# A node gather of a graph layer: no bound on its indices, and one gather of forty as 128 one-row transfers

## The chip, the core and the metric

One NeuronCore of a Trainium2 chip runs the whole kernel. The metric is the device time in microseconds, the median of several executions. Five engines work side by side: TensorE (PE; its weight loads are PEld), VectorE (DVE), ScalarE (ACT), GpSimd (POOL) and SyncE (SP). Each has a queue of instructions of its own, run in order, and they meet at semaphores only.

## What is computed

One layer of a graph network over 12500 nodes of 64 features and 212500 edges, which are sorted by their destination:

```python
h = maximum(layernorm(x), 0)
msg = relu(concatenate([h[src], edge_attr], axis=1) @ W_pre + b_pre)   # 212500 x 128
z = segment_sum(msg, dst) / maximum(deg, 1)                            # 12500 x 128
out = x + where(deg > 0, relu(z @ W_up + b_up) + h, h)
```

`deg` counts the edges of each destination. All values are float32; `src` and `dst` are int32.

## The kernel before

**Tiles.** The edges are cut into 415 chunks of 512 (`CHUNKS`), each four tiles (`J = 4`) of 128 edges, one edge to a partition. A chunk's input lies in one of ten ring buffers `comb[k]` (128 x 4 x 128): the right 64 columns are the edge attributes, loaded by SP in one transfer (L220), the left 64 the source nodes' features, gathered by POOL with four indirect DMAs, one per tile (L361 to L367), each with a bound on its 128 indices. The table that they read, `h_table`, is the normalized x, which the kernel writes to DRAM at its start; the first ten chunks read x itself.

**Stages of a chunk n.** PE transposes the four tiles (L514, `turn`), ACT copies the result out of PSUM (L448, `chunk`), PE multiplies by `W_pre` (L520, `multiply`), DVE adds the bias and cuts at zero in one maximum (L749), PE sums messages into a window of 64 destinations by a one-hot matrix that DVE made (L530), and DVE adds the window into `acc` (L762, L764). In program order PE does `turn(n)`, `multiply(n - 1)`, `sum_window(n - 2)`. Twice per body a slice of finished nodes is staged by ACT (L453), projected by PE (L537, L538), finished by DVE and stored by SP (L286).

**Loops.** The first 15 chunks (`FIRST`) are unrolled, then 40 loop bodies (`BODIES`) of ten chunks follow, chunk number 10 i + 15 + u for u = 0 to 9, and a tail of 20 edges. On POOL a body is forty gathers (L378 to L386).

**Order and queues.** A ring buffer is free again when PE has transposed its chunk: SP's edge load and POOL's gathers for chunk n wait for the count `turned` to reach n - 9. SP's body has two groups. Each starts with a load of the next 640 x 4 source indices into one of two buffers `src_idx`, for which SP waits until the gathers that used that buffer have landed (L265); five edge loads, a store and two loads for the projection follow (L277, L278, L286). POOL waits for the index load of each group (`idx_in`). PE's `turn` waits for the edge load and the four gathers of its chunk (L511, L512).

Of the kernel before, what the change touches and what calls it, by code (L numbers as in the profile page):

```python
# [5 lines left out]
def gnn_kernel(nc, x, src, dst, edge, W_pre, b_pre, W_up, b_up, out):  # L6
    f32, i32 = mybir.dt.float32, mybir.dt.int32
# [29 lines left out]
    PAIRS = RAW // 2  # L37


    NK = N // P  # L40
    MAIN = NK * P
    REST = N - MAIN
# [29 lines left out]

    dst_steps = dst[0:TAIL0].rearrange("(i e) -> i e", i=STEPS)
    DROWS = STEPS // 16 * 16
    src_steps = src[0:TAIL0].rearrange("(i u p j) -> i p u j", i=STEPS, u=U, p=P)
    edge_chunks = edge[0:TAIL0, :].rearrange("(c p j) f -> c p j f", p=P, j=J)
    x_main = x[0:MAIN, :].rearrange("(p k) f -> p k f", k=NK)
# [4 lines left out]
    with ExitStack() as ctx:  # L82
        def sb(name, shape, dt=f32):
            return ctx.enter_context(nc.sbuf_tensor(name, shape, dt))
# [39 lines left out]

        comb = [sb(f"comb{k}", [P, J, F]) for k in range(RING)]
        src_idx = [sb(f"src_idx{k}", [P, U, J], i32) for k in range(2)]
        onehot = [sb(f"onehot{k}", [P, J, WIN]) for k in range(U)]
        comb_t = [sb(f"comb_t{k}", [F, J, P]) for k in range(2)]
        msg = [sb(f"msg{k}", [P, J, F]) for k in range(2)]
# [50 lines left out]

        edge_in = [sem(f"edge_in{k}") for k in range(RING)]
        h_in = [sem(f"h_in{k}") for k in range(RING)]
        idx_loads_begun, gathers_begun = sem("idx_loads_begun"), sem("gathers_begun")
        turned, evacuated, multiplied = sem("turned"), sem("evacuated"), sem("multiplied")
        msg_ready, onehot_ready, summed, added = sem("msg_ready"), sem("onehot_ready"), sem("summed"), sem("added")
# [21 lines left out]

        def after_loop(e):
            return LOOP_FIN * FIN + e * 2 * NP

        block = ctx.enter_context(nc.Block())

        @block.sync
        def _(sp):
# [73 lines left out]
            def load_more():  # L288
                sp.wait_ge(h_stored, 16 * (len(PIECES) + 1))
                for e in range(EXTRA):  # L290
                    sp.dma_start(more_x[e][:, :, :], nodes_of(x, after_loop(e), NP)).then_inc(more_in, 16)
                    sp.dma_start(more_h[e][:, :, :], nodes_of(h_table, after_loop(e), NP)).then_inc(more_in, 16)

            for i in range(2):
                load_next_idx(LAG + 2 * i, 1, i + 1)
                for u in range(U):
                    load_next_edges(FIRST + RING * i + u, U + u)
                if i == 0:
                    load_more()
                else:  # L300
                    load_part(2 * i - 1, 1)
                load_next_idx(LAG + 2 * i + 1, 0, i + 2)
                for u in range(U):
                    load_next_edges(FIRST + RING * i + U + u, u)
                if i == 0:
                    load_part(0, 0)
                else:
                    store_result(0, 0)
                    load_next_part(2, 0)
            with sp.Fori(2, BODIES) as i:  # L310
                load_next_idx(2 * i + LAG, 1, i + 1)
                for u in range(U):
                    load_next_edges(RING * i + (FIRST + u), U + u)
                store_result(2 * i - 3, 1)
                load_next_part(2 * i - 1, 1)
                load_next_idx(2 * i + (LAG + 1), 0, i + 2)
                for u in range(U):
                    load_next_edges(RING * i + (FIRST + U + u), u)
                store_result(2 * i - 2, 0)
                load_next_part(2 * i, 0)  # L320
            load_next_part(LOOP_FIN - 1, 1)
# [27 lines left out]
        @block.gpsimd  # L349
        def _(pool):  # L350
            pool.memset(ident[:, :], 0.0).then_inc(pool_prep, 1)
            pool.wait_ge(pool_prep, 1)
            pool.affine_select(out=ident[:, :], in_=ident[:, :], compare_op=ALU.not_equal, fill=1.0,
                               base=0, pattern=[[-1, P]], channel_multiplier=1).then_inc(consts_made, 1)
            pool.iota(iota[:, 0:WIN], pattern=[[1, WIN]], base=0, channel_multiplier=0,
                      allow_small_or_imprecise_dtypes=True).then_inc(consts_made, 1)

            pool.iota(base_min[:, :], pattern=[[FIN, STEPS]], base=-(LAG - 1) * FIN, channel_multiplier=0
                      ).then_inc(consts_made, 1)

            def gather(k, table, index):  # L361
                pool.sem_inc(gathers_begun, 1)  # L362
                for j in range(J):
                    pool.indirect_dma_start(  # L364
                        out=comb[k][:, j, 0:D], out_offset=None, in_=table[:, :],
                        in_offset=bass.IndirectOffsetOnAxis(ap=index[:, j:j + 1], axis=0),
                        bounds_check=N - 1).then_inc(h_in[k], 16)  # L367

            for n in range(RAW):
                if n % U == 0:  # L370
                    pool.wait_ge(idx_in[n // U], 16)
                gather(n, x, src_idx[n // U][:, n % U, :])
            pool.wait_ge(h_stored, 16 * (len(PIECES) + 1))
            pool.wait_ge(idx_in[0], 32)
            for n in range(RAW, FIRST):
                pool.wait_ge(turned, n - (RING - 1))
                gather(n % RING, h_table, src_idx[0][:, n % U, :])
            with pool.Fori(0, BODIES) as i:  # L378
                pool.wait_ge(idx_in[1], 16 * i + 32)
                for u in range(U):  # L380
                    pool.wait_ge(turned, RING * i + (FIRST + u - (RING - 1)))  # L381
                    gather(U + u, h_table, src_idx[1][:, u, :])
                pool.wait_ge(idx_in[0], 16 * i + 48)
                for u in range(U):
                    pool.wait_ge(turned, RING * i + (FIRST + U + u - (RING - 1)))  # L385
                    gather(u, h_table, src_idx[0][:, u, :])  # L386
            pool.wait_ge(tail_in, 16 * 4)
            pool.indirect_dma_start(
                out=tail_comb[:, 0:D], out_offset=None, in_=h_table[:, :],
                in_offset=bass.IndirectOffsetOnAxis(ap=tail_src[:, 0:1], axis=0),  # L390
                bounds_check=N - 1).then_inc(tail_h_in, 16)

            pool.wait_ge(flag_ready, 1)
            flag = pool.value_load(n_outside[0:1, 0:1], min_val=0, max_val=FLAG_MAX)
            with pool.If(flag > 0):
                pool.wait_ge(onehot_ready, CHUNKS)
                pool.iota(iota[:, :], pattern=[[1, GN]], base=0, channel_multiplier=0,
                          allow_small_or_imprecise_dtypes=True).then_inc(iota_wide, 1)
                with pool.Fori(0, GT) as t:
                    pool.wait_ge(g_in, 48 * t + 48)  # L400
                    pool.sem_inc(gathers_begun, 1)
                    pool.indirect_dma_start(
                        out=comb[0][0:GE, 0, 0:D], out_offset=None, in_=h_table[:, :],
                        in_offset=bass.IndirectOffsetOnAxis(ap=g_src[:, 0:1], axis=0),
                        bounds_check=N - 1).then_inc(g_h_in, 16)
            with pool.Else():
                pool.nop()

        @block.scalar
        def _(act):  # L410
# [51 lines left out]
                        act.wait_ge(base_turned, 1)  # L462
                    clear(*ZEROINGS[n - ZERO0])
            act.wait_ge(acc_zero, 2 + len(ZEROINGS))
            with act.Fori(0, BODIES) as i:
                for u in range(RING):
                    chunk(RING * i + (FIRST + u), FIRST + u)
                    if u % U == 2:

                        act.wait_ge(added, RING * i + (FIRST + u - 2))  # L470
                        act.wait_ge(deg_added, RING * i + (FIRST + u - 2))
                        stage((2 * i + u // U) * FIN, HALF)
            act.wait_ge(turned, DONE)
            act.activation(comb_t[CHUNKS % 2][:, 0, 0:TAIL], ps_t[CHUNKS % 2][:, 0:TAIL], ACT.Copy).then_inc(evacuated, 1)

# [19 lines left out]
        def _(pe):  # L495
# [11 lines left out]
                                        dst_f[:, u * CHUNK + j:(u + 1) * CHUNK:J], ident[0:STEPS, 0:STEPS])  # L507
                last.then_inc(rel_turned, 1)

            def turn(n, k, uses):  # L510
                pe.wait_ge(edge_in[k], 16 * uses)  # L511
                pe.wait_ge(h_in[k], 16 * J * uses)  # L512
                for j in range(J):
                    last = pe.transpose(ps_t[k % 2][:, j * P:(j + 1) * P], comb[k][:, j, :], ident[:, :])  # L514
                last.then_inc(turned, 1)
# [42 lines left out]
            def body(i):  # L558
                for u in range(RING):
                    n, k = RING * i + (FIRST + u), FIRST + u  # L560

                    turn(n, k % RING, i + (2 if u < U else 3))
                    multiply(n - 1, k - 1)
                    sum_window(n - 2, k - 2)
                    if u % U == 3:
                        pe.wait_ge(staged, 2 * i + (u // U + 1))
                        project(HALF)

            with pe.Fori(0, MIDDLE) as i:
                body(i)  # L570
            pe.wait_ge(out_cols, 1)
            pe.matmul(ps_cnt[0:1, 0:2], ones[:, 0:1], outside[:, :], start=True, stop=False)
# [353 lines left out]
```

## Time and profile before

| | us |
|---|---|
| median of three executions | 2213.7 (2212.64 to 2213.84) |
| the profiled execution | 2214.31 |
| its span, first to last instruction | 2212.3 |
| POOL busy in the span | 1684.5 (76%) |
| PE / DVE / ACT busy | 1451.8 / 970.0 / 324.1 |
| mean granted clock of PE, as a share of full speed | 0.774 |

The busy time of an engine counts its data instructions; register, semaphore and DMA-issuing instructions are not in it. "Idle before" a group is the time in which its engine did nothing just ahead of the group's instructions, put down to what ended it; "issue" is idle time that no other engine ended. A name with a q behind the engine (SPq, POOLq) is an instruction of the engine's queue. A DMA's issue and its landing are two things: the issue is the time that the queue spends on the instruction.

### The profile page before, as it was taken

How to read it: one execution, taken by the hardware profiler on the slowest of the kernel's cores; microseconds unless marked ns; L12 is line 12 of the kernel's file. 1: busy time of each engine (PE TensorE's matmuls, PEld its weight loads, DVE VectorE, ACT ScalarE, POOL GpSimd, SP SyncE). 2: the span in 40 equal slices, each digit the busy share in tenths (PEclk: the TensorE clock that was granted, in tenths of full speed). 3: DMA queues.
4: the chain of work that ended last, by engine and by line, in shares of the span. 5: the costliest groups of instructions: out<-in, count | busy, mean ns of one | idle time of the engine just before them, and what ended most of it. 6: DMA issues, size and time to landing. Idle time of an engine off the chain costs nothing.

```text
span 2212.3 us, 34667 instructions
## 1 busy us (share of the span) xinstructions
PE 1451.8 (66%) x8994; PEld 1400.1 (63%) x8994; DVE 970.0 (44%) x2750; ACT 324.1 (15%) x587; POOL 1684.5 (76%) x1669
## 2 busy tenths in 40 slices
PE   1866666766666666666666666666676766666766
PEld 1866566666666666666656666666566766666666
DVE  6744444444444444444454444444444444444444
ACT  5411111111111111111111111111111111111111
POOL 7777777777777777777777777777777777777775
PEclk9877887777777787777778677777877777777787
DMA  6322322222222232222222223222222222322221
GB/s 181 69 53 56 61 57 53 53 53 53 53 53 53 56 61 57 53 53 53 53 54 54 53 55 60 58 53 53 53 53 53 53 53 55 61 58 53 53 55 21
DMA packets 370160, 127.06 MB, mean 57 GB/s; under 512 B 342209, under 2 KB 342475, under 8 KB 370059
## 3 DMA queue, kind: packets, MB, share of 16 engines
q1 hardware_dynamic: 316990, 72.34, 15.3%
q0 software_dynamic: 53152, 54.51, 13.6%
q8 instruction: 7, 0.11, 0.0%
q14 instruction: 11, 0.09, 0.0%
HBM read 120.30 MB, written 6.40 MB: 57 GB/s over the span
## 4 chain that ended last, share of the span: by engine, by line
POOL 71%; issue 22%; POOLq 3%; DVE 1%; ACT 1%; PE 1%; DMA 1%; DVEq 0%; SPq 0%; ACTq 0%
POOL comb L364 71%; POOLq L364 2%; ACT nodes L425 1%; DVE stats L637 1%; POOLq L362 0%; POOLq L381 0%; POOLq L385 0%; DMA nodes<-in_x_dram 0%; DMA src_idx<-in_src_dram 0%; POOLq L378 0%; PE bank L520 0%; PE bank L530 0%; DMA comb<-h_table,src_idx 0%; PE bank L537 0%; DVE nodes L647 0%
## 5 line engine op out<-in xcount | busy, mean ns | idle before, releaser
L364 POOL DMA_INDIRECT comb<-h_table,src_idx x1620 | 1641.0, 1013 | 494.2 <-issue 493.9
L514 PE MATMUL bank<-ident,comb 128*128 128x128 f32 x1660 | 351.8, 350 | 705.1 <-DMA comb<-h_table,src_idx 695.4
L749 DVE TENSOR_TENSOR msg<-bank,b_neg 128x512 f32<-128x512 f32 x415 | 287.0, 692 | 1100.2 <-PE bank L520 1099.3
L514 PEld LDWEIGHTS bank<-ident,comb 128*128 128x128 f32 x1660 | 231.3, 176 | 753.4 <-issue 543.0
L520 PE MATMUL bank<-w_pre,comb_t 128*128 128x128 f32 x3320 | 644.0, 359 | 26.8 <-ACT comb_t L448 26.5
L520 PEld LDWEIGHTS bank<-w_pre,comb_t 128*128 128x128 f32 x3320 | 603.3, 271 | 28.5 <-issue 24.3
L530 PEld LDWEIGHTS bank<-onehot,msg 128*128 128x128 f32 x3320 | 561.8, 255 | 1.0 <-DVE msg L749 0.9
L530 PE MATMUL bank<-onehot,msg 128*128 128x64 f32 x3320 | 554.6, 326 | 0.5 <-DVE msg L749 0.5
L448 ACT ACTIVATE comb_t<-bank 128x512 f32<-128x512 f32 x415 | 247.6, 597 | 1839.7 <-PE bank L514 1834.7
L759 DVE TENSOR_REDUCE deg_win<-onehot 128x64 f32<-128x256 f32 x415 | 244.6, 589 | 57.9 <-issue 17.0
L742 DVE TENSOR_TENSOR onehot<-iota,rel_cols 128x256 f32<-128x256 f32 x415 | 176.2, 425 | 9.0 <-issue 8.9
L762 DVE TENSOR_TENSOR acc<-acc,bank 128x64 f32 x415 | 89.4, 215 | 33.1 <-PE bank L530 31.6
L764 DVE TENSOR_TENSOR acc<-acc,deg_win 128x64 f32 x415 | 94.2, 227 | 5.0 <-issue 0.5
L537 PE MATMUL bank<-w_up,sums 128*75 128x65 f32 x324 | 53.2, 257 | 2.7 <-ACT sums L453 2.7
L538 PE MATMUL bank<-b_last,sums 128*75 128x65 f32 x324 | 52.2, 253 | 0.0
L364 POOL DMA_INDIRECT comb<-in_x_dram,src_idx x40 | 41.5, 1038 | 14.0 <-issue 13.7
L537 PEld LDWEIGHTS bank<-w_up,sums 128*75 128x75 f32 x324 | 41.7, 174 | 2.8 <-issue 2.8
L538 PEld LDWEIGHTS bank<-b_last,sums 128*75 128x75 f32 x324 | 40.8, 171 | 0.0
L453 ACT ACTIVATE sums<-acc 128x300 f32 (+1 forms) x81 | 36.4, 450 | 4.7 <-DVE acc L860 4.6
L774 DVE SCALAR_TENSOR_TENSOR upd<-bank,deg_inv 75x128 f32<-75x128 f32 (+1 forms) x82 | 23.6, 287 | 2.9
L778 DVE TENSOR_TENSOR res<-upd,xh 75x128 f32<-75x128 f32 x80 | 23.0, 287 | 2.8
L425 ACT ACTIVATE nodes<-nodes,shift,rstd 128x64 f32<-128x64 f32 x68 | 23.0, 425 | 3.2 <-DVE shift L667 3.2
(96 smaller groups left out, 151.3 us busy)
## 6 DMA issues: line engine op xcount, KB each, us to landing
comb<-in_edge_attr_dram SPq DMA_DIRECT2D x415, 128.0 KB, 2.8
comb<-h_table,src_idx POOLq DMA_INDIRECT x1620, 2.5
x_part<-in_x_dram SPq DMA_DIRECT2D x80, 37.5 KB
h_part<-h_table SPq DMA_DIRECT2D x80, 37.5 KB
out_dram<-res SPq DMA_DIRECT2D x80, 37.5 KB
nodes<-in_x_dram SPq DMA_DIRECT2D x3, 768.0 KB, 10.2
h_table<-nodes SPq DMA_DIRECT2D x3, 768.0 KB
src_idx<-in_src_dram SPq DMA_DIRECT2D x83, 10.0 KB
```

The lines of the kernel that those rows point to most:

```text
L364: pool.indirect_dma_start(out=comb[k][:, j, 0:D], out_offset=None, in_=table[:, :], in_offset=bass.IndirectOffsetOnAxis(ap=index[:, j:j + ...
L448: act.activation(comb_t[k % 2][:, :, :], ps_t[k % 2][:, :].rearrange("p (j e) -> p j e", j=J), ACT.Copy).then_inc(evacuated, 1)
L514: last = pe.transpose(ps_t[k % 2][:, j * P:(j + 1) * P], comb[k][:, j, :], ident[:, :])
L520: last = pe.matmul(ps_m[k % 2][:, j * F:(j + 1) * F], comb_t[k % 2][:, j, :], w_pre[:, :], start=True, stop=True)
L530: last = pe.matmul(ps_w[k % 2][:, 0:WIN], msg[k % 2][:, j, :], onehot[k % U][:, j, :], start=(j == 0), stop=(j == J - 1))
L537: pe.matmul(o, sums[:, 0, q, 0:p], w_up[:, :], start=True, stop=False)
L538: last = pe.matmul(o, sums[:, 1, q, 0:p], b_last[:, :], start=False, stop=True)
L742: dve.tensor_tensor(onehot[k % U][:, :, :], iota[:, 0:WIN].unsqueeze(1).broadcast_to([P, J, WIN]), rel.unsqueeze(2).broadcast_to([P, J, WI ...
L749: dve.tensor_tensor(msg[k % 2][:, :, :], ps_m[k % 2][:, :].rearrange("p (j f) -> p j f", j=J), b_neg[:, :].unsqueeze(1).broadcast_to([P, J ...
L759: dve.tensor_reduce(deg_win[:, :], onehot[k % U][:, :, :].rearrange("p j w -> p w j"), AX.X, ALU.add).then_inc(deg_summed, 1)
L762: dve.tensor_tensor(z, z, ps_w[k % 2][:, 0:WIN], ALU.add).then_inc(added, 1)
L764: dve.tensor_tensor(deg, deg, deg_win[:, :], ALU.add).then_inc(deg_added, 1)
```

## The change

First, all indirect DMAs lose their bound (`bounds_check=None`). Second, in bodies 1 to 39 the last tile (`ROW_J = 3`) of chunk u = 2 (`ROW_U`, ring buffer 7) is no longer gathered by POOL. SP loads that tile's 128 source indices into one partition (`row_idx`), once per body. From there the indices are read into registers, 10 or 11 at a time, and each moves one row of 64 values with a transfer of its own: rows 0 to 63 by SP in its own body i, spread behind the edge loads of u = 3 to 8, rows 64 to 127 by ACT in the body before, spread behind the evacuations of u = 3 to 8. Waits are added: SP's load of `row_idx` waits until ACT's rows of the body before last have landed, SP and ACT wait for `row_idx` ahead of their first rows, and PE waits for both queues' rows ahead of that chunk's transposes. For this, body 0 of POOL and PE and the last body of ACT stand outside of their loops. The core of the diff:

```diff
@@ -37,6 +37,18 @@
+    ROW_U = 2
+    ROW_K = U + ROW_U
+    ROW_J = J - 1
+    ROW_HALF = P // 2
+    ROW_AT = range(3, 9)
+    ROW_CUTS = [q * ROW_HALF // len(ROW_AT) for q in range(len(ROW_AT) + 1)]
+    ROW_DONE = 16 * ROW_HALF // 2
+    assert all(sum(ROW_CUTS[q + 1] - ROW_CUTS[q] for q in range(h, len(ROW_AT), 2)) * 16 == ROW_DONE for h in range(2))
+    assert ROW_K == (FIRST + ROW_U) % RING and ROW_U < ROW_AT[0]
@@ -72,6 +84,7 @@
     DROWS = STEPS // 16 * 16
+    src_tiles = src[0:TAIL0].rearrange("(c p j) -> c p j", p=P, j=J)
     src_steps = src[0:TAIL0].rearrange("(i u p j) -> i p u j", i=STEPS, u=U, p=P)
@@ -124,6 +137,7 @@
         src_idx = [sb(f"src_idx{k}", [P, U, J], i32) for k in range(2)]
+        row_idx = sb("row_idx", [1, P], i32)
         onehot = [sb(f"onehot{k}", [P, J, WIN]) for k in range(U)]
@@ -180,6 +194,9 @@
         h_in = [sem(f"h_in{k}") for k in range(RING)]
+        row_idx_in, row_loads_begun = sem("row_idx_in"), sem("row_loads_begun")
+        act_rows_begun = sem("act_rows_begun")
+        rows_by_sp, rows_by_act = ([sem(f"rows_by_{name}{h}") for h in range(2)] for name in ("sp", "act"))
         idx_loads_begun, gathers_begun = sem("idx_loads_begun"), sem("gathers_begun")
@@ -207,6 +224,13 @@
+        def fetch_rows(eng, kind, first, past, landed):
+            nodes_read = nc.values_load_multi_w_load_instructions(
+                row_idx[0:1, first:past], engines=[kind], min_val=0, max_val=N - 1,
+                skip_runtime_bounds_check_because="the sources are nodes")[1]
+            for p, node in zip(range(first, past), nodes_read):
+                eng.dma_start(comb[ROW_K][p:p + 1, ROW_J, 0:D], h_table[bass.ds(node, 1), :]).then_inc(landed, 16)
@@ -291,17 +315,37 @@
+            def load_row_idx(i):
+                if not isinstance(i, int) or i > 1:
+                    for h in range(2):
+                        sp.wait_ge(rows_by_act[h], ROW_DONE * (i - 1))
+                    sp.sem_inc(row_loads_begun, 1)
+                sp.dma_start(row_idx[:, :].unsqueeze(2), src_tiles[bass.ds(RING * i + (FIRST + ROW_U), 1), :, ROW_J:ROW_J + 1],
+                             allow_slow_non_contiguous=True).then_inc(row_idx_in, 16)
+            def load_body_edges(i, u, with_rows=True):
+                load_next_edges(RING * i + (FIRST + u), (U + u) % RING)
+                if with_rows and u in ROW_AT:
+                    q = u - ROW_AT[0]
+                    if q == 0:
+                        sp.wait_ge(row_idx_in, 16 * i)
+                        sp.sem_inc(row_loads_begun, 1)
+                    fetch_rows(sp, mybir.EngineType.SP, ROW_CUTS[q], ROW_CUTS[q + 1], rows_by_sp[q % 2])
...
                 load_next_idx(LAG + 2 * i, 1, i + 1)
+                if i > 0:
+                    load_row_idx(i)
                 for u in range(U):
-                    load_next_edges(FIRST + RING * i + u, U + u)
+                    load_body_edges(i, u, i > 0)
                 if i == 0:
...
                 load_next_idx(LAG + 2 * i + 1, 0, i + 2)
-                for u in range(U):
-                    load_next_edges(FIRST + RING * i + U + u, u)
+                for u in range(U, RING):
+                    load_body_edges(i, u, i > 0)
                 if i == 0:
...
@@ -358,13 +403,13 @@
-            def gather(k, table, index):
+            def gather(k, table, index, tiles=J):
                 pool.sem_inc(gathers_begun, 1)
-                for j in range(J):
+                for j in range(tiles):
                     pool.indirect_dma_start(
...
                         in_offset=bass.IndirectOffsetOnAxis(ap=index[:, j:j + 1], axis=0),
-                        bounds_check=N - 1).then_inc(h_in[k], 16)
+                        bounds_check=None).then_inc(h_in[k], 16)
@@ -375,20 +420,24 @@
                 gather(n % RING, h_table, src_idx[0][:, n % U, :])
-            with pool.Fori(0, BODIES) as i:
+            def gather_body(i, row_tile):
                 pool.wait_ge(idx_in[1], 16 * i + 32)
...
                     pool.wait_ge(turned, RING * i + (FIRST + u - (RING - 1)))
-                    gather(U + u, h_table, src_idx[1][:, u, :])
+                    gather(U + u, h_table, src_idx[1][:, u, :], ROW_J if row_tile and u == ROW_U else J)
                 pool.wait_ge(idx_in[0], 16 * i + 48)
...
+            gather_body(0, False)
+            with pool.Fori(1, BODIES) as i:
+                gather_body(i, True)
             pool.wait_ge(tail_in, 16 * 4)
...
                 in_offset=bass.IndirectOffsetOnAxis(ap=tail_src[:, 0:1], axis=0),
-                bounds_check=N - 1).then_inc(tail_h_in, 16)
+                bounds_check=None).then_inc(tail_h_in, 16)
...
@@ -462,14 +511,27 @@
             act.wait_ge(acc_zero, 2 + len(ZEROINGS))
-            with act.Fori(0, BODIES) as i:
+            act.wait_ge(h_stored, 16 * (len(PIECES) + 1))
+            def body(i, with_rows):
                 for u in range(RING):
                     chunk(RING * i + (FIRST + u), FIRST + u)
+                    if with_rows and u in ROW_AT:
+                        q = u - ROW_AT[0]
+                        if q == 0:
+                            act.wait_ge(row_idx_in, 16 * i + 16)
+                            act.sem_inc(act_rows_begun, 1)
+                        fetch_rows(act, mybir.EngineType.Activation, ROW_HALF + ROW_CUTS[q], ROW_HALF + ROW_CUTS[q + 1],
+                                   rows_by_act[q % 2])
                     if u % U == 2:
...
+            with act.Fori(0, BODIES - 1) as i:
+                body(i, True)
+            body(BODIES - 1, False)
             act.wait_ge(turned, DONE)
@@ -507,9 +569,16 @@
-            def turn(n, k, uses):
+            def turn(n, k, uses, bodies=0):
                 pe.wait_ge(edge_in[k], 16 * uses)
-                pe.wait_ge(h_in[k], 16 * J * uses)
+                if isinstance(bodies, int) and bodies == 0:
+                    pe.wait_ge(h_in[k], 16 * J * uses)
+                else:
+                    pe.wait_ge(h_in[k], 16 * (J - 1) * bodies + 16 * J * 2)
+                    for h in range(2):
+                        pe.wait_ge(rows_by_sp[h], ROW_DONE * bodies)
+                        pe.wait_ge(rows_by_act[h], ROW_DONE * bodies)
                 for j in range(J):
@@ -559,14 +628,15 @@
-                    turn(n, k % RING, i + (2 if u < U else 3))
+                    turn(n, k % RING, i + (2 if u < U else 3), i if u == ROW_U else 0)
                     multiply(n - 1, k - 1)
...
-            with pe.Fori(0, MIDDLE) as i:
+            body(0)
+            with pe.Fori(1, MIDDLE) as i:
                 body(i)
```

## Rows read from the trace of the kernel before

**Rows 1.** the page's busy line, and the chain that ended last by engine
```profile
PE 1451.8 (66%) x8994; PEld 1400.1 (63%) x8994; DVE 970.0 (44%) x2750; ACT 324.1 (15%) x587; POOL 1684.5 (76%) x1669
...
POOL 71%; issue 22%; POOLq 3%; DVE 1%; ACT 1%; PE 1%; DMA 1%; DVEq 0%; SPq 0%; ACTq 0%
```

**Rows 2.** the page's costliest groups: instructions | busy us, mean ns | idle before
```profile
L364 POOL DMA_INDIRECT comb<-h_table,src_idx x1620 | 1641.0, 1013 | 494.2 <-issue 493.9
L514 PE MATMUL bank<-ident,comb 128*128 128x128 f32 x1660 | 351.8, 350 | 705.1 <-DMA comb<-h_table,src_idx 695.4
...
L448 ACT ACTIVATE comb_t<-bank 128x512 f32<-128x512 f32 x415 | 247.6, 597 | 1839.7 <-PE bank L514 1834.7
```

**Rows 3.** one loop body as a stretch, by engine; last clock, DMA share, GB/s
```profile
1008.30:1061.00 52.70, 34.43 (x216) 33.16 (x216) 22.14 (x60) 6.66 (x12) 40.54 (x40) 0.77 0.28 55
```

**Rows 4.** timeline of POOL over successive gathers: start us, us, ... [idle before]
```profile
1000.48 1.01 POOL L364 DMA_INDIRECT comb<-h_table,src_idx  x1 [0.30 <-issue]
1001.79 1.01 POOL L364 DMA_INDIRECT comb<-h_table,src_idx  x1 [0.30 <-issue]
1003.11 1.01 POOL L364 DMA_INDIRECT comb<-h_table,src_idx  x1 [0.31 <-issue]
```

**Rows 5.** instructions of the gathers' lines, ns min/median/max, and of the tail's gather
```profile
L364 POOLq MOVE  x1660: 29/29/29, 2.9 to 2175.5; - x185
L364 POOL DMA_INDIRECT comb<-h_table,src_idx x1620: 1006/1010/1246, 58.1 to 2191.5; - x180
...
L362 POOLq EVENT_SEMAPHORE  x415: 17/17/1552, 2.9 to 2171.6; - x139
...
L385 POOLq ALU_OP  x200: 32/32/32, 95.1 to 2171.5; - x100
...
L388 POOL DMA_INDIRECT tail_comb<-h_table,tail_src x1 | 1.0, 967 | 0.3 <-issue 0.3
```

**Rows 6.** timeline of the Sync queue over the first group of a loop body
```profile
1008.51 0.39 SPq L216 DMA_DIRECT2D src_idx<-in_src_dram  x1
1009.20 3.76 SPq L220 DMA_DIRECT2D comb<-in_edge_attr_dram  x5
...
1014.27 0.37 SPq L278 DMA_DIRECT2D h_part<-h_table  x1
```

**Rows 7.** waits of the Sync queue: us in total, times, longest
```profile
SPq L265 <- DMA comb<-h_table,src_idx: 1550.2, 79, 21.2
```

**Rows 8.** DMA issues of the Sync queue by line, ns min/median/max
```profile
L248 SPq DMA_DIRECT2D b_col<-in_L_gnn_b_pre_dram x1: 432/432/432, 22.8 to 22.8; - x1
...
L242 SPq DMA_DIRECT2D base_row<-in_dst_dram x1: 292/292/292, 14.6 to 14.6; - x1
...
L250 SPq DMA_DIRECT2D tail_dst<-in_dst_dram x1: 326/326/326, 23.7 to 23.7; - x1
...
L327 SPq DMA_DIRECT2D out_dram<-more_res x2: 263/264/264, 2208.3 to 2209.9; - x2
```

**Rows 9.** instructions of the edge load's line, ns min/median/max
```profile
L220 SPq DMA_DIRECT2D comb<-in_edge_attr_dram x415: 539/543/1719, 5.4 to 2145.4; - x139
L220 SPq FUSED_REGOPS  x380: 46/46/52, 165.8 to 2145.2; - x190
L220 SPq MOVE comb<-in_edge_attr_dram x380: 29/29/29, 165.9 to 2145.3; - x190
```

**Rows 10.** register loads of one value each, ns min/median/max
```profile
L753 DVEq TENSOR_LOAD <-base_ok x415: 299/305/557, 58.3 to 2201.7; - x139
...
L329 SPq TENSOR_LOAD <-n_outside x1: 586/586/586, 2210.2 to 2210.2; - x1
```

**Rows 11.** timeline of TensorE over one chunk at the higher clock
```profile
1008.41 0.63 PE L514 MATMUL bank<-ident,comb 128*128 128x128 f32 x4 [0.75 <-DMA comb<-h_table,src_idx]
...
1008.87 1.06 PE L520 MATMUL bank<-w_pre,comb_t 128*128 128x128 f32 x8
...
1009.77 1.00 PE L530 MATMUL bank<-onehot,msg 128*128 128x64 f32 x8
```

More of the change, by code:

```diff
@@ L311, in _ @@
                 load_next_idx(2 * i + LAG, 1, i + 1)
+                load_row_idx(i)
                 for u in range(U):
-                    load_next_edges(RING * i + (FIRST + u), U + u)
+                    load_body_edges(i, u)
                 store_result(2 * i - 3, 1)
@@ L316, in _ @@
                 load_next_idx(2 * i + (LAG + 1), 0, i + 2)
-                for u in range(U):
-                    load_next_edges(RING * i + (FIRST + U + u), u)
+                for u in range(U, RING):
+                    load_body_edges(i, u)
                 store_result(2 * i - 2, 0)
@@ L404, in _ @@
                         in_offset=bass.IndirectOffsetOnAxis(ap=g_src[:, 0:1], axis=0),
-                        bounds_check=N - 1).then_inc(g_h_in, 16)
+                        bounds_check=None).then_inc(g_h_in, 16)
             with pool.Else():
```

## The prediction

> **What bounds the kernel now.** I read the engines' busy shares and the chain that ended last first [rows 1]: GpSimd (POOL) is busy 76% of the span, and 71% of the chain is its gathers, 22% "issue", which is the gap ahead of each. The table of the costliest groups [rows 2] gives the price of one gather: 1641.0 us busy and 494.2 us idle before them, over 1620 gathers, is 1.318 us each, so a loop body of forty is 52.7 us. The same table shows who waits: TensorE's transposes stand 695.4 us waiting for gathered rows, and ScalarE's evacuation 1834.7 us waiting for TensorE. POOL itself waits for nobody but itself. One body in stretches [rows 3] agrees: in 52.70 us POOL is busy 40.54 (x40), ACT 6.66, DVE 22.14, PE 34.43 at a granted clock of 0.77. The reader should keep two numbers: 52.7 us for a body, and 51.4 us for a body of 39 gathers. The Sync queue and ScalarE have nearly all of that free today, and the change spends it.
>
> **The gathers.** In bodies 1 to 39 one gather of forty goes, 39 x 1.318 = 51.4 us of POOL's time. Without a bound one register MOVE a gather may go as well: 29 ns, 1660 of them [rows 5]. I cost it at nothing. The starts of successive gathers [rows 4] stand 1.31 to 1.32 us apart, and the gap is 0.30 us both ahead of the second to fourth gather of a chunk, where only the MOVE lies, and ahead of the first, where an ALU operation and a semaphore instruction are added (32 and 17 ns, [rows 5]). What the queue does between two gathers is hidden in a gap that something else sets. If that cover were gone the MOVE would be worth at most 1660 x 0.029 = 48 us. A shorter gather without the comparison is possible too. The tail's gather of 20 rows takes 967 ns, against a median of 1010 for 128 rows [rows 5], so everything that depends on rows is some 43 ns, of which the comparison is a part: a gain between 0 and 1621 x 0.043 = 70 us, a loss no likelier than a gain since nothing is added to the instruction. I take 0, since a comparison is the smaller part of the work on a row.
>
> **The Sync queue.** Today it issues in one body [rows 6] two index loads, ten edge loads, two stores and four loads of parts, in two groups of 6.1 us from the first issue to the end of the last (1008.51 to 14.27 + 0.37); with the wait and the register instructions ahead, 6.4 us, so 12.8 us a body. The rest it waits, 1550.2 us in 79 waits for gathers [rows 7]. The change adds to each of 39 bodies:
> - the load of 128 indices to one partition: 0.43 us like the one of 128 single elements [rows 8], with its register instructions some 0.7 us;
> - 64 row transfers. The issue itself: 292 ns for a single element, 326 ns for 20 [rows 8]; I take 0.31, since one row lies by these two. Ahead of it stand a register operation and a MOVE, as ahead of every address found at run time [rows 9]: 46 and 29 ns, with the gaps between them 0.20 us, since four edge loads in a row stand (3.76 - 0.54) / 4 = 0.80 us apart, 0.26 beyond their 0.543, of which an ALU operation for the wait and its gap are some 0.07. So 0.51 us a row, 32.6 us a body. Bounds: 0.36 (the lowest issue in the trace, 263 ns, and a MOVE alone) and 0.69 (0.43 and 0.26);
> - six register loads of 10 or 11 node numbers. The trace has loads of one value only: 305 ns on VectorE, 586 on the Sync queue [rows 10]. A load of 11 is between 0.31 us, if it costs what one value costs, and 10.7 x 0.305 = 3.25 us, if each value does. Register operations without a memory take 29 to 46 ns, so nearly all of 305 is a trip to memory, and the question is how many trips a load makes. No row decides that; I take the middle, 1.8 us, 10.8 us a body.
>
> Sum: 12.8 + 0.7 + 32.6 + 10.8 = 56.9 us a body. That is over 51.4 and over 52.7. Work issued by one queue in order can't overlap with itself, and the edge loads and the index loads for POOL stand in the same queue behind the row transfers. So the bound goes from POOL to the Sync queue. In the body's second half the queue has 43 of the 64 rows, 22 us, plus four register loads, over 35 us with its other work, where POOL needs 26 for five chunks. The rows for chunk 10i+17 are then late first, by some 17 us, which the ring of ten chunks absorbs; what it can't absorb is the 4.2 us by which each body is longer than before.
>
> The Trainium skill, in "Runtime: NRT & Kernel Launch", section "Instruction fetch mechanics", puts a register load at about 200 ns per register even in bulk; it speaks of loads from HBM, while these are from the on-chip memory. By it 64 values would cost 12.8 us a body in place of my 10.8, and the time would be some 80 us more than forecast. No row here has a load of several values.
>
> **ScalarE.** It gets the other 64 rows, in six bunches, one behind each of six evacuations: 10.7 x 0.51 + 1.8 + 0.1 = 7.3 us a bunch, against 5.3 us that a chunk takes now. The evacuation of 0.60 us [rows 2] runs beside, since the queue goes on as soon as it has started it, if the transfers don't wait for it. TensorE waits for each evacuation before it multiplies, so six chunks run at 7.3 us, 44 us. The other four are caught up at TensorE's pace, 0.63 + 1.06 + 1.00 = 2.7 us a chunk at its higher clock [rows 11]; three of these lie between the last bunch and the next first, 8 us, with a projection 0.9. So ScalarE and TensorE together need some 53 us a body: over 51.4 as well, but below the Sync queue's 56.9. Each bunch also waits for the index load, which the Sync queue starts only when chunk 10i+19's gathers have landed; that costs a lag, not a rate. VectorE with 22.14 us of 52.7 is no limit. The DMA engines' share is 0.28 [rows 3]; 128 single rows in place of one gather of 128 rows add packets, not bytes, and I leave this at nothing: the cover is the 72% that are free.
>
> **The time.** The profiled execution took 2214.31 us around a span of 2212.3; the median of the three is 2213.7, 0.6 below. 39 bodies x (56.9 - 52.7) = +164 us. At the end the last row chunk is number 407 of 415: TensorE works off the eight behind it at 2.7 us, 22 us, where POOL took five chunks of 5.3, 26 us, from the same point of the queue; some -5 us. 2214.3 + 164 - 5 = **2373 us**.
>
> **The rivals.**
> - **Everything is hidden; faster.** If a load of 11 values is near the price of one (below 0.9 us at 0.51 a row), the Sync queue's body is 46.1 + 6 x 0.6 = 49.7 us and fits under POOL's 51.4. Then the change is worth what POOL loses, 2214.3 - 51.4 = 2163 us, down to 2093 if the unbounded gather is 43 ns shorter. For it: the low end of the register load's bounds, and the free time of both queues. Against it: the row transfers alone with today's work are 46.1 us, so 5.3 us are left for six loads. The point from which it turns is 51.4 us a body on the Sync queue. Chance 0.32.
> - **Even.** The queue's body lands near 52.7, load at 1.1 us: 2210 to 2218. Chance 0.09.
> - **ScalarE is the bound.** If its transfers wait for the evacuation to end, 0.6 us is added to each bunch: 53 + 3.6 = 56.6, and with a dearer issue there than on the Sync queue it passes 56.9. 2214.3 + 39 x 3.9 - 5 = 2361 to 2450. In the trace ScalarE issues no transfer, so nothing speaks for a different price. Chance 0.06.
> - **Each value costs a whole load.** 3.25 us x 6: 65.6 us a body, 2214.3 + 39 x 12.9 - 5 = 2712. Chance 0.05.
> - **The change doesn't do what it says**: the bound's removal leaves the gather at 1.318 us. This is in my sum already, and alone would move nothing.
>
> **How the numbers follow.** Forecast (the Sync queue bounds, 52.9 to 62 us a body, own range 2222 to 2560) 0.48; with the two other slow cases 0.59 slower, 0.09 within 0.2%, which is about what a measurement of this kernel can tell from no change, and 0.32 faster. The range goes from 2150, with most of the hidden case, to 2560; left out are the dearest loads and the far end of the shorter gather. Both ends of row and load price together (0.36 and 0.31; 0.69 and 3.25) I hold for under 1 in 20 each.
>
> **What the profile after should show.** POOL's gathers at the same 1.31 us, with the gap's "issue" partly turned into waits for index loads or for TensorE. The Sync queue's groups of instructions: 2496 row transfers near 0.31 us, 234 register loads near 1.8, and hardly any of the 1550 us of waits left. TensorE's wait for gathers moved to its waits for rows and for ScalarE. The forecast is wrong if the register load is under 0.9 us, if a row costs under 0.43 us with its register operations, or if the gather itself becomes clearly shorter: then the chain still lies on POOL, and the time is below 2170.

## The result, and the profile after

The changed kernel takes 2293.8 us in the median against 2213.6 for the kernel before, a ratio of 1.0364 with a 95% interval of 1.0346 to 1.0382: 80 us slower. The profiled execution took 2295.01 us around a span of 2293.2.

The page of the changed kernel, the chain that ended last by engine and by line:

```profile
PE 1477.9 (64%) x8994; PEld 1403.8 (61%) x8994; DVE 971.6 (42%) x2750; ACT 320.0 (14%) x587; POOL 1549.7 (68%) x1630
...
SPq 67%; issue 19%; PE 4%; ACTq 4%; DVE 2%; POOL 2%; ACT 1%; DMA 1%; DVEq 0%; POOLq 0%
SPq L233 30%; SPq L229 21%; SPq L244 9%; ACTq L233 3%; PE bank L589 2%; POOL comb L409 2%; SPq L310 1%; SPq L240 1%; PE bank L599 1%; ACTq L229 1%; SPq L301 1%; PE bank L583 1%; SPq L302 1%; SPq L324 1%; ACT nodes L474 1%
```

In [rows 1] 71% of the chain were POOL's gathers. Now POOL has 2%, and 67% are the Sync queue's: 30% row transfers (L233), 21% register loads (L229), 9% edge loads (L244). POOL is busy 68% of the span where it was 76%.

The waits of the Sync queue for gathers, all its waits between 170 and 2200 us, and then those of POOL (us in total, times, longest):

```profile
SPq L289 <- DMA comb<-h_table,src_idx: 24.8, 3, 16.7
```

```profile
SPq L244 <- PE bank L583: 1.0, 1, 1.0
```

```profile
POOL comb L409 <- issue: 470.6, 1543, 0.3
...
POOL comb L409 <- DMA src_idx<-in_src_dram: 122.9, 32, 6.5
...
POOL comb L409 <- PE bank L583: 113.2, 46, 7.1
```

The 1550.2 us that the Sync queue spent waiting for gathers [rows 7] are 24.8, and through the loop, from 170 to 2200 us, it waits 1.0 us for anything at all. POOL, which waited for nobody, waits 122.9 us for the index loads that stand in the Sync queue, and 113.2 us for ring buffers.

The instructions of the added lines and of the gathers' line, ns min/median/max:

```profile
L324 SPq DMA_DIRECT2D row_idx<-in_src_dram x39: 606/612/627, 110.6 to 2205.7; - x39
```

```profile
L229 ACTq TENSOR_LOAD <-row_idx x234: 1159/2556/2632, 113.0 to 2240.4; - x117
L229 SPq TENSOR_LOAD <-row_idx x234: 1158/2710/2778, 114.4 to 2249.3; - x117
```

The same line for two single loads of the Sync queue, the first and the fourth of one body:

```profile
L229 SPq TENSOR_LOAD <-row_idx x1: 1246/1246/1246, 1053.9 to 1053.9; - x1
L229 SPq TENSOR_LOAD <-row_idx x1: 1400/1400/1400, 1079.0 to 1079.0; - x1
```

```profile
L233 ACTq DMA_DIRECT2D comb<-h_table x2496: 213/213/698, 114.4 to 2247.1; - x192
L233 SPq FUSED_REGOPS  x2496: 37/37/51, 115.6 to 2256.2; - x192
L233 SPq MOVE comb<-h_table x2496: 29/29/42, 115.7 to 2256.3; - x192
L233 SPq DMA_DIRECT2D comb<-h_table x2496: 219/225/315, 115.8 to 2256.3; - x192
```

```profile
L409 POOL DMA_INDIRECT comb<-h_table,src_idx x1581: 938/944/1239, 58.4 to 2255.4; - x198
```

The first row gives the length of a body, since `row_idx` is loaded once in each: (2205.7 - 110.6) / 38 = 55.13 us, against 52.7 before. The six loads of a body start at the values 0, 10, 21, 32, 42 and 53 of the queue's 64. A value has four bytes, so the first and the fourth start at a multiple of 16 bytes of the list; these two take 1.25 and 1.40 us, the other four 2.71. The last row answers to [rows 5]: a gather takes 944 ns in the median, not 1010, and the MOVE's row is gone.

The timeline of the Sync queue over one body (start us, us), which answers to [rows 6]:

```profile
1049.03 0.40 SPq L240 DMA_DIRECT2D src_idx<-in_src_dram  x1
1049.83 0.62 SPq L324 DMA_DIRECT2D row_idx<-in_src_dram  x1
1050.70 2.99 SPq L244 DMA_DIRECT2D comb<-in_edge_attr_dram  x4
1055.31 4.16 SPq L233 DMA_DIRECT2D comb<-h_table  x10
1059.74 0.56 SPq L244 DMA_DIRECT2D comb<-in_edge_attr_dram  x1
1063.23 4.35 SPq L233 DMA_DIRECT2D comb<-h_table  x11
...
1073.78 4.41 SPq L233 DMA_DIRECT2D comb<-h_table  x11
1078.45 0.55 SPq L244 DMA_DIRECT2D comb<-in_edge_attr_dram  x1
1080.61 4.11 SPq L233 DMA_DIRECT2D comb<-h_table  x10
```

Where [rows 6] had 6 us of work and then some 20 us of waiting in each half, there is no free stretch left. What looks like a gap is a register load: 1059.74 + 0.56 to 1063.23 is a load of 11 numbers, 1078.45 + 0.55 to 1080.61 one of 10. The bunches of rows give a row's pitch, (4.35 - 0.23) / 10 = 0.41 us.

### The profile page after: what moved, and what is told of

The parts are those of the page before. It is cut to its first block, busy times and chain, and to the rows that moved or that the text cites. A ratio compares the mean times of both kernels' runs of the same rounds, so it can differ in the third digit from the quotient of the medians.

```text
span 2293.2 us, 48830 instructions
## 1 busy us (share of the span) xinstructions
PE 1477.9 (64%) x8994; PEld 1403.8 (61%) x8994; DVE 971.6 (42%) x2750; ACT 320.0 (14%) x587; POOL 1549.7 (68%) x1630
## 4 chain that ended last, share of the span: by engine, by line
SPq 67%; issue 19%; PE 4%; ACTq 4%; DVE 2%; POOL 2%; ACT 1%; DMA 1%; DVEq 0%; POOLq 0%
SPq L233 30%; SPq L229 21%; SPq L244 9%; ACTq L233 3%; PE bank L589 2%; POOL comb L409 2%; SPq L310 1%; SPq L240 1%; PE bank L599 1%; ACTq L229 1%; SPq L301 1%; PE bank L583 1%; SPq L302 1%; SPq L324 1%; ACT nodes L474 1%
## 5 line engine op out<-in xcount | busy, mean ns | idle before, releaser
L409 POOL DMA_INDIRECT comb<-h_table,src_idx x1581 | 1508.7, 954 | 692.8 <-issue 458.7
L589 PE MATMUL bank<-w_pre,comb_t 128*128 128x128 f32 x3320 | 663.9, 364 | 471.0 <-ACT comb_t L497 470.7
L589 PEld LDWEIGHTS bank<-w_pre,comb_t 128*128 128x128 f32 x3320 | 595.4, 269 | 531.0 <-ACT comb_t L497 506.7
L599 PEld LDWEIGHTS bank<-onehot,msg 128*128 128x128 f32 x3320 | 576.0, 260 | 1.8 <-DVE msg L819 1.7
L599 PE MATMUL bank<-onehot,msg 128*128 128x64 f32 x3320 | 575.3, 335 | 1.0 <-DVE msg L819 1.0
L583 PE MATMUL bank<-ident,comb 128*128 128x128 f32 x1660 | 343.3, 345 | 176.4 <-DMA comb<-h_table 158.5
L583 PEld LDWEIGHTS bank<-ident,comb 128*128 128x128 f32 x1660 | 269.4, 199 | 181.3 <-issue 171.9
L606 PE MATMUL bank<-w_up,sums 128*75 128x65 f32 x324 | 62.6, 290 | 141.3 <-ACT sums L502 141.3
L832 DVE TENSOR_TENSOR acc<-acc,bank 128x64 f32 x415 | 89.6, 216 | 49.1 <-PE bank L599 47.8
L502 ACT ACTIVATE sums<-acc 128x300 f32 (+2 forms) x81 | 36.8, 454 | 261.7 <-issue 255.9
L607 PE MATMUL bank<-b_last,sums 128*75 128x65 f32 x324 | 60.5, 283 | 0.0
```

What stands on the lines that cost most here:

```text
L409: pool.indirect_dma_start(out=comb[k][:, j, 0:D], out_offset=None, in_=table[:, :], in_offset=bass.IndirectOffsetOnAxis(ap=index[:, j:j + ...
L589: last = pe.matmul(ps_m[k % 2][:, j * F:(j + 1) * F], comb_t[k % 2][:, j, :], w_pre[:, :], start=True, stop=True)
L599: last = pe.matmul(ps_w[k % 2][:, 0:WIN], msg[k % 2][:, j, :], onehot[k % U][:, j, :], start=(j == 0), stop=(j == J - 1))
L606: pe.matmul(o, sums[:, 0, q, 0:p], w_up[:, :], start=True, stop=False)
```

## The experiments

Theory: the changed kernel is bound by what the Sync queue has to issue in order, and the largest part of it that could be had cheaper is the register loads, whose price hangs on where they start. Rivals: ScalarE with TensorE behind it bounds as well; the loads' price goes by the number of values; POOL's gathers still matter.

**The bound alone.** `e1_nobound` is the kernel before with only the bound gone.

```diff
-                        bounds_check=N - 1).then_inc(h_in[k], 16)
+                        bounds_check=None).then_inc(h_in[k], 16)
...
```

> The kernel before with only the bound of the gathers gone. In the changed kernel a gather takes 944 ns in the median against 1010 before, with the same gap of 0.30 us. Theory (the comparison costs time inside the gather, and POOL still bounds here): 1621 x 0.066 = 107 us less, 2107 us, gathers 1.25 us apart. Rival (the shorter gather of the changed kernel came from POOL having fewer competitors or more slack there, not from the bound): about 2214 us, gathers 1.31 us apart.

Measured: 2117.3 us against 2211.9, ratio 0.9568 (0.9552 to 0.9584). The group of gathers (busy us, mean ns | idle before) and POOL's timeline:

```profile
L364 POOL DMA_INDIRECT comb<-h_table,src_idx x1620 | 1547.9, 956 | 495.6 <-issue 492.8 <-DMA src_idx<-in_src_dram 1.9 <-PE bank L514 0.9
```

```profile
999.48 0.95 POOL L364 DMA_INDIRECT comb<-h_table,src_idx  x1 [0.31 <-issue]
1000.73 0.95 POOL L364 DMA_INDIRECT comb<-h_table,src_idx  x1 [0.30 <-issue]
```

The mean gather falls from 1013 [rows 2] to 956 ns, and the idle time before the gathers stays (495.6 against 494.2 us). 1660 x 0.057 = 95 us, and 94.6 were measured. I had used the difference of the medians, 66 ns, and so expected 10 us too much; the mean is the number that adds up.

**The MOVE or the comparison.** `e7_reg_bound` keeps the bound, but holds it in a register that is loaded once.

```diff
...
+            bound = pool.value_load(bound_at[0:1, 0:1], min_val=0, max_val=N)
...
-                        bounds_check=N - 1).then_inc(h_in[k], 16)
+                        bounds_check=bound).then_inc(h_in[k], 16)
```

> The kernel before with the bound kept, but read once from a register that is loaded at the start, so that the MOVE ahead of each gather goes and the comparison stays (the tail's gather is left as it was). Theory (the MOVE is hidden in the gap of 0.30 us, and what the unbounded kernel gains, 57 ns in the mean, is inside the gather): gathers of 1010 ns, 1.31 us apart, 2212 us as before. Rival (the MOVE is what costs): about 2117 us as without a bound.

Measured: 2216.5 us against 2217.3, ratio 0.9998 (0.9988 to 1.0007).

```profile
L369 POOL DMA_INDIRECT comb<-h_table,src_idx x1620 | 1641.2, 1013 | 493.8 <-issue 493.8
```

```profile
999.68 1.01 POOL L369 DMA_INDIRECT comb<-h_table,src_idx  x1 [0.30 <-issue]
1000.99 1.01 POOL L369 DMA_INDIRECT comb<-h_table,src_idx  x1 [0.30 <-issue]
```

The MOVE ahead of each loop gather is gone from the trace, and mean and gap are as before to the nanosecond. So the MOVE was hidden, and the 57 ns belong to the check, inside the gather.

**The row transfers alone.** `e2_bound_rows` is the changed kernel with the bound put back (the inverse of the first diff, in all three places).

> The changed kernel with the bound put back, so the row transfers alone. Theory (the Sync queue bounds the changed kernel at some 55 us a body, and POOL with 39 gathers of 1.318, 51.4 us, still fits under it): unchanged at 2294 us, POOL's waits for index loads and for TensorE smaller. Rival (POOL's shorter gather pays part of the loss in the changed kernel): some 100 us more, 2395 us.

Measured: 2298.8 us, ratio to before 1.0393 (1.0375 to 1.0410), against 1.0364 for the change whole: the two differ by 0.3% of before, some 6 us, and their intervals overlap. Its bodies are as long (first and last index load):

```profile
L324 SPq DMA_DIRECT2D row_idx<-in_src_dram x39: 607/612/627, 112.7 to 2210.0; - x39
```

(2210.0 - 112.7) / 38 = 55.19 us against 55.13. Gathers dearer by 57 ns change a body by 0.06 us, where POOL has 39 of them. So the gain of 95 us that the bound's removal brings by itself is nearly all lost in the changed kernel, because POOL is not what it waits for. The first of these loads starts 2.1 us later (112.7 against 110.6). The start is still POOL's to set: its first gather of `h_table` comes at 57.8 us here and at 58.4 in the changed kernel, and some 42 gathers follow ahead of that load in either; 42 x 0.057 is 2.4.

**The loads cut at multiples of four.** `e3_aligned`, on both queues:

```diff
-    ROW_CUTS = [q * ROW_HALF // len(ROW_AT) for q in range(len(ROW_AT) + 1)]
+    ROW_CUTS = [0, 12, 24, 32, 44, 56, 64]
```

The list gives the starts: 0, 12, 24, 32, 44 and 56, all multiples of four values.

> The changed kernel with the register loads cut at multiples of four values (12, 12, 8, 12, 12, 8 in place of 10, 11, 11, 10, 11, 11), on both queues. In the changed kernel a load of 11 takes 2.7 us on the Sync queue and one of 10 takes 1.2 to 1.4. Theory (a load that starts at a multiple of 16 bytes fetches four values a trip, any other one value a trip): 12 values in about 0.9 us, 8 in 0.65, so the Sync queue's body falls from 55 to about 46 us, below POOL's 39 x 1.25 = 48.8; POOL bounds again, and the time is that of the unbounded kernel less 39 gathers, 2107 - 49 = 2058 us. Rival (the price goes by the number of values, with a step between 10 and 11): 12 values in 2.9 us or more, body 55 us or more, 2294 us or more. Second rival (ScalarE and TensorE bound beside the Sync queue): the loads shorten, but the time stays above 2150.

Measured: 2069.8 us against 2211.9, ratio 0.9356 (0.9341 to 0.9372).

```profile
L229 ACTq TENSOR_LOAD <-row_idx x234: 717/955/1022, 112.6 to 2011.6; - x117
L229 SPq TENSOR_LOAD <-row_idx x234: 956/1130/1252, 114.1 to 2022.4; - x117
```

```profile
L324 SPq DMA_DIRECT2D row_idx<-in_src_dram x39: 607/612/627, 110.3 to 1981.1; - x39
```

```profile
POOL comb L409 <- issue: 473.4, 1552, 0.3
POOL comb L409 <- PE bank L583: 20.4, 67, 0.3
POOL comb L409 <- DMA src_idx<-in_src_dram: 4.1, 2, 2.1
```

The same 64 values in six loads, four of them one or two values longer and two of them three shorter, take 1.13 us a load in the median on the Sync queue, not 2.71. A body is (1981.1 - 110.3) / 38 = 49.23 us, near 39 unbounded gathers at 1.26, 49.1, and POOL's waits for others are back to 25 us, most of them no longer than its gap of 0.30. The time is 142 us below the kernel before and 224 us below the change. Against the unbounded kernel alone it gains 47.5 us, where 39 gathers of 1.26 us are 49. It lies 12 us above the 2058 expected, 10 of which are those by which the unbounded kernel was misjudged.

**One queue at a time.** `e4_sp_aligned` and `e5_act_aligned` cut the loads so on one of the two queues; the other keeps 10 and 11.

```diff
+    ALIGNED = [0, 12, 24, 32, 44, 56, 64]
...
-    fetch_rows(sp, mybir.EngineType.SP, ROW_CUTS[q], ROW_CUTS[q + 1], rows_by_sp[q % 2])
+    fetch_rows(sp, mybir.EngineType.SP, ALIGNED[q], ALIGNED[q + 1], rows_by_sp[q % 2])
```

> The changed kernel with the loads cut at multiples of four on the Sync queue alone; ScalarE's stay as they are. Theory (only the Sync queue bounds; ScalarE with TensorE needs about 9.4 + 12.6 + 25 = 47 us a body, just under POOL's 48.8): 2058 to 2090 us. Rival (ScalarE's bunches with TensorE's wait for them bound as well): near 2290 us, or at whatever their own body takes.

> The changed kernel with the loads cut at multiples of four on ScalarE's queue alone; the Sync queue's stay at 10 and 11. Theory (the Sync queue alone bounds the changed kernel): unchanged, 2290 to 2300 us, though ScalarE's loads fall from 2.56 to about 0.95 us. Rival (ScalarE with TensorE shares the bound): clearly faster, 2250 us or less.

Measured: 2065.5 us with the Sync queue's loads cut (ratio 0.9338, 0.9319 to 0.9357), 2295.1 with ScalarE's (1.0351, 1.0330 to 1.0372). ScalarE's loads did fall in the second:

```profile
L230 ACTq TENSOR_LOAD <-row_idx x234: 712/957/1047, 112.9 to 2235.1; - x117
L230 SPq TENSOR_LOAD <-row_idx x234: 1161/2709/2787, 114.4 to 2248.7; - x117
```

The first has its index loads at:

```profile
L325 SPq DMA_DIRECT2D row_idx<-in_src_dram x39: 606/612/627, 109.8 to 1976.9; - x39
```

The whole difference lies in the Sync queue. ScalarE with its dear loads runs at (1976.9 - 109.8) / 38 = 49.13 us a body when the Sync queue lets it, so it did not bound the change. The first is 4 us below `e3_aligned`: its 1581 gathers in the loop are busy 1504.7 us, not 1509.5. Why a gather is 3 ns shorter there is not shown.

**The same numbers, one word further.** `e6_shifted` moves the list so that no load starts at a multiple of 16 bytes.

```diff
-        row_idx = sb("row_idx", [1, P], i32)
+        row_idx = sb("row_idx", [1, P + 4], i32)[:, 1:P + 1]
```

> The changed kernel with the list of 128 node numbers moved by one word, so that no load starts at a multiple of 16 bytes; the numbers of values stay 10 and 11. Theory (the price goes by where a load starts): the two loads of 10 that took 1.25 to 1.4 us take some 2.46, ten times 0.246; 2.3 us more in each of 39 bodies, 2294 + 90 = 2384 us. Rival (the price goes by the number of values): the loads of 10 stay at 1.3 us, 2294 us.

Measured: 2380.5 us against 2217.3, ratio 1.0737 (1.0719 to 1.0755).

```profile
L229 SPq TENSOR_LOAD <-row_idx x234: 2290/2710/2734, 114.6 to 2335.2; - x117
```

```profile
L324 SPq DMA_DIRECT2D row_idx<-in_src_dram x39: 607/612/627, 110.8 to 2289.2; - x39
```

No load is below 2.29 us any more, where the shortest were 1.16. A body is (2289.2 - 110.8) / 38 = 57.33 us, 2.20 more, and 39 x 2.20 = 86 us: 2294 + 86 = 2380. The number of values was untouched, so the price goes by the start. That the list itself begins at a multiple of 16 bytes is inferred from these prices; its address is not on record. The run also shows that time put into the Sync queue comes out at the end one for one.

**Bound and cut loads.** `e8_aligned_bound` is `e3_aligned` with the bound put back: the case in which the row transfers are hidden and the gathers keep their price.

> The bound put back, the row transfers with loads cut at multiples of four: the prediction's rival in which everything is hidden. Theory (the Sync queue needs about 48 us a body, POOL 39 x 1.318 = 51.4): POOL bounds, 39 x 1.318 = 51 us less than before, about 2161 us. Rival (the rows' price reappears elsewhere, in waits of TensorE for rows or of POOL for index loads): above 2180 us.

Measured: 2172.1 us against 2217.3, ratio 0.9793 (0.9776 to 0.9809), 45 us less than before.

```profile
POOL comb L409 <- issue: 490.9, 1602, 2.0
POOL comb L409 <- PE bank L583: 5.5, 18, 0.3
POOL comb L409 <- DMA src_idx<-in_src_dram: 0.3, 1, 0.3
```

```profile
L409 POOL DMA_INDIRECT comb<-h_table,src_idx x1581 | 1610.6, 1019 | 482.8 <-issue 477.3 <-PE bank L583 5.5
```

POOL waits for nobody (its waits for TensorE are no longer than the gap), so it bounds again, and the gain is that of the gathers taken away but for 6 us. A gather takes 1019 ns in the mean here against 1013 before, and 1581 x 0.006 is 9 us; why it is 6 ns longer beside the row transfers is not shown.

## Why the prediction was right, and where its sizes were off

The direction and the mechanism were right: POOL stops being the bound, the Sync queue takes its place, and 39 bodies grow. The prediction's number, 2373, was 79 us too high, about twice the loss. The terms of its sum, one by one:

| us a body | forecast | measured | from |
|---|---|---|---|
| row transfers, 64 on the Sync queue | 32.6 | 26.2 | pitch 0.41, not 0.51 |
| register loads, six | 10.8 | 13.5 | 4 x 2.71 and 1.25 + 1.40 |
| all else on the Sync queue | 13.5 | 15.4 | 55.13 less the two above |
| body | 56.9 | 55.1 | |

The row's price was the term that was mis-sized most. A row is a transfer of one piece to one partition, and its issue takes 225 ns, below the 263 that was the lowest issue in the trace before; the register work around it is 0.19 us, close to the forecast's 0.20. The issue was taken from loads of one and of twenty pieces [rows 8] that ran once, ahead of the loop; why those took longer is not shown. The loads came out above the middle that the prediction chose, because four of the six cost 0.25 us a value and so lie nearer to the upper bound of 3.25 us than to the middle. The rest was under-counted by 1.9 us: the index load is 0.61 us where 0.43 was taken, and each bunch's first row and the return of the loop cost more. The errors partly cancel; but the loss is a small difference of two large numbers, and the 1.8 us that are left of 56.9 are 43% of the 4.2 us by which a body was to grow. The first index load of body 1 and that of body 39, before and after, divide the loss:

```profile
112.34 0.39 SPq L216 DMA_DIRECT2D src_idx<-in_src_dram  x1
2115.20 0.40 SPq L216 DMA_DIRECT2D src_idx<-in_src_dram  x1
```

```profile
110.14 0.39 SPq L240 DMA_DIRECT2D src_idx<-in_src_dram  x1
2204.86 0.41 SPq L240 DMA_DIRECT2D src_idx<-in_src_dram  x1
```

The 38 bodies between them grow by 91.9 us. The stretch ahead of them is 2.2 us shorter, and the stretch from the start of body 39 to the end of the span falls from 97.1 to 88.3 us, so 8.8 shorter: 80.9 us in all, which is the difference of the spans. The forecast counted 39 bodies and took 5 us off at the end.

The direction owes something to luck. The prediction named three signs of its being wrong, and two of them came: a row with its register operations costs 0.41 us, under 0.43, and the gather became clearly shorter. With the row at its measured price and a load at the 1.8 us that the prediction took, its sum is 12.8 + 0.7 + 26.2 + 10.8 = 50.5 us, under the 51.4 that it gave POOL, and by its own rule the forecast would have been a faster kernel. Loads dearer by 2.7 us a body and the 1.9 us of the rest made up for it. The load's price was the middle between two bounds because no row decided it, and it decides the sign: with six loads of 1.13 us `e3_aligned` is faster than the kernel before.

The bound's removal was forecast at nothing, with 0 to 70 us as its range; by itself it is worth 95 us, outside of that range. The two parts of that step have different fates. That the MOVE is hidden was right, as `e7_reg_bound` shows. That the comparison's price is a part of what depends on rows was wrong: it is 57 of 1013 ns in the mean, more than the 43 ns by which a gather of 128 rows exceeds one of 20 [rows 5], so the row count was no upper bound. The tail's gather of 20 rows in the changed kernel shows why, against 967 ns in [rows 5]:

```profile
L437 POOL DMA_INDIRECT tail_comb<-h_table,tail_src x1 | 0.9, 898 | 0.3 <-issue 0.3
```

It is 69 ns shorter, and the same gather takes 966 to 970 ns in each of the four kernels with the bound there and 894 to 899 in each of the six without: what the bound costs hardly depends on the number of rows. In the changed kernel the bound hardly matters (`e2_bound_rows`).

ScalarE was put at 53 us a body, below the Sync queue, and didn't bound; that size was too high, since `e4_sp_aligned` shows that it fits into 49. Its row issue is 213 ns and its loads 2.56 us. The turning point given to the rival in which everything is hidden, 51.4 us a body on the Sync queue, fits the two kernels with the bound: `e2_bound_rows` with 55.2 is slower than before, and `e8_aligned_bound`, whose six loads are some 7 us a body cheaper, is faster. The loads decide it: with loads of 1.13 us the time falls to 2172 with the bound, where the rival said 2163, and to 2070 without.

The Trainium skill's figure of about 200 ns per register ("Runtime: NRT & Kernel Launch", "Instruction fetch mechanics") comes near the loads that start off a 16-byte multiple, some 0.23 to 0.25 us a value here, though it speaks of another memory. It doesn't hold for loads that start on one: 12 values in 0.96 us on ScalarE are 0.08 a value.

Of what the profile was to show, the waits of the Sync queue (24.8 us left) and TensorE's new waits came. The page's groups have TensorE waiting for ScalarE's evacuation and for rows:

```profile
L589 PE MATMUL bank<-w_pre,comb_t 128*128 128x128 f32 x3320 | 663.9, 364 | 471.0 <-ACT comb_t L497 470.7
...
L583 PE MATMUL bank<-ident,comb 128*128 128x128 f32 x1660 | 343.3, 345 | 176.4 <-DMA comb<-h_table 158.5
```

The gathers' pitch of 1.31 us was not kept; it is 1.25.

## What to carry to other kernels

A queue that looks idle has a budget, and here work moved onto it was priced by its instructions more than by its bytes: 64 transfers of 256 bytes and six register loads were 40 of a body's 55 us, while one edge load of 128 KB is issued in 0.54 us [rows 9]. Two edits that come together should be run apart: the one here was worth 95 us and was spent, and more, by the other, and one line about where a load starts decided the sign. Where node numbers are read into registers as here, the list is best cut at multiples of 16 bytes.

## What the hardware showed that was not expected

- A register load's price depends on its start. On the Sync queue 11 values from a start off a 16-byte multiple take 2.71 us, 10 from one on it 1.16 to 1.40; loads of 8 and 12 from one on it take 0.96 to 1.25, 1.13 in the median. Starts at a multiple of 8 bytes alone (values 10 and 42) are as dear as the odd ones. On ScalarE 12 values take 0.96 and the shortest load, of 8, takes 0.72.
- The bound of a gather of 128 rows costs 57 ns in the mean inside the gather; the MOVE that brings it to the queue costs nothing, in a gap of 0.30 us that neither of the two changes.
- A transfer of one row of 256 bytes is issued in 225 ns by the Sync queue and 213 by ScalarE, and with its address from a register the Sync queue starts one each 0.41 us.
